# Gate/up and down by one level of Strassen's scheme in a perceiver layer

**Trace summary.** The page is one execution under the profiler, slowest core; times in us unless marked ns, Lnnn a source line. Parts: engine busy times, 40 slices in busy tenths (PEclk is TensorE's granted clock), DMA queues, the critical chain, the costliest instruction groups (busy, mean ns, idle before and its releaser), DMA issues.

```text
span 801.1 us, 9146 instructions
## 1 busy us (share of the span) xinstructions
PE 752.9 (94%) x3472; PEld 377.9 (47%) x3472; DVE 305.1 (38%) x560; ACT 222.4 (28%) x334; POOL 94.3 (12%) x182
## 2 busy tenths in 40 slices
PE   0749879999999999999999999999999999999997
PEld 0414436788664444444444444444444444444443
DVE  3787878988742223333323222333321010100101
ACT  1869948875331111111111111111110000000000
POOL 0000000003021111111111111111111111111100
PEclk9979989999999999999999999999999999999999
DMA  7989996999989999999988888889888988889500
GB/s 298 423 344 423 421 397 268 421 414 233 213 195 176 157 152 151 151 153 155 152 149 151 152 156 152 149 150 154 154 152 141 159 154 155 152 151 150 126 0 27
DMA packets 35784, 160.84 MB, mean 201 GB/s; under 512 B 4784, under 2 KB 5040, under 8 KB 27312
## 3 DMA queue, kind: packets, MB, share of 16 engines
q0 software_dynamic: 24816, 90.71, 64.2%
q1 hardware_dynamic: 10944, 69.79, 21.3%
HBM read 246.47 MB, written 2.10 MB: 310 GB/s over the span
## 4 chain that ended last, share of the span: by engine, by line
PE 89%; DVE 6%; ACT 3%; DMA 1%; issue 1%; SPq 0%; DVEq 0%; ACTq 0%
PE bank L423 48%; PE bank L463 24%; PE bank L367 9%; PE bank L316 4%; PE bank L370 3%; ACT q L504 2%; PE bank L309 1%; DVE stats L642 1%; DVE conv L706 1%; DMA small<-in_x_zp 1%; DVE X L726 1%; DVE xt L681 1%; ACT q L489 1%; PE bank L405 0%; DVE L L660 0%
## 5 line engine op out<-in xcount | busy, mean ns | idle before, releaser
L423 PE MATMUL bank<-xt,raw 128*128 128x512 f16 (+1 forms) x1856 | 387.4, 372 | 0.2 <-DVE xt L681 0.2
L423 PEld LDWEIGHTS bank<-xt,raw 128*128 128x128 f16 x1856 | 181.5, 98 | 206.1 <-issue 0.6
L463 PE MATMUL bank<-raw,hid 128*128 128x512 f16 x896 | 193.6, 379 | 0.0
L463 PEld LDWEIGHTS bank<-raw,hid 128*128 128x128 f16 x896 | 87.7, 98 | 105.7
L822 DVE SCALAR_TENSOR_TENSOR xt<-bank,us,xt 128x256 f32<-128x256 f32 x56 | 27.1, 484 | 176.2 <-ACT xt L597 176.2
L316 PE MATMUL bank<-conv,xt 128*128 128x512 f16 x256 | 61.6, 405 | 18.5 <-DVE conv L706 18.5
L884 DVE TENSOR_TENSOR L<-bank,L 128x512 f32<-128x512 f32 (+1 forms) x9 | 5.6, 631 | 180.0 <-PE bank L463 180.0
L597 ACT ACTIVATE xt<-bank,us 128x256 f32<-128x256 f32 x56 | 26.6, 476 | 169.2 <-PE bank L423 169.2
L504 ACT ACTIVATE q<-raw,small 128x2048 uint8<-128x2048 f32 x32 | 64.0, 2088 | 0.1
L595 ACT ACTIVATE xt<-bank 128x256 f32<-128x256 f32 x56 | 21.5, 384 | 141.3 <-PE bank L423 136.7
L316 PEld LDWEIGHTS bank<-conv,xt 128*128 128x128 f16 (+1 forms) x256 | 26.3, 103 | 52.5 <-issue 26.4
(11 more groups left out here) (77 smaller groups left out, 391.4 us busy)
## 6 DMA issues: line engine op xcount, KB each, us to landing
raw<-in_ctx SPq DMA_DIRECT2D x32, 1024.0 KB, 10.6
raw<-in_gate POOLq DMA_DIRECT2D x56, 512.0 KB, 5.1
raw<-in_up POOLq DMA_DIRECT2D x56, 512.0 KB, 5.0
raw<-in_down POOLq DMA_DIRECT2D x56, 512.0 KB, 5.0
raw<-in_mask_t SPq DMA_DIRECT2D x16, 1024.0 KB, 11.8
raw<-in_w_t SPq DMA_DIRECT2D x15, 1024.0 KB, 9.7
X<-in_x SPq DMA_DIRECT2D x2, 1024.0 KB, 6.7
out<-X POOLq DMA_DIRECT2D x6, 256.0 KB, 6.6
```

The source lines that it names most:

```text
L423: last = nc.tensor.matmul(bank[2 * j + g][:, :].rearrange("p (h r) -> p h r", h=2)[:, :, rows], w16[:, slot, k * P:(k + 1) * P], xnt[:, k, ...
L463: last = nc.tensor.matmul(bank[2 * q + b][:, :], hid[:, c * 4 + m, h, b * P:(b + 1) * P], w16[:, n % SLOTS, m * BANK:(m + 1) * BANK], star ...
```

**Starting point.**

| what | value |
|---|---|
| three timed executions, median | 802.75 us |
| the profiled execution, its own time | 803.06 us |
| its span in the profile | 801.1 us |
| TensorE matmul busy | 752.9 us, 94% |
| VectorE busy | 305.1 us, 38% |
| ScalarE busy | 222.4 us, 28% |
| GpSimd busy | 94.3 us, 12% |
| share of the chain that ended last | TensorE 89%; its line for gate/up 48%, for down 24% |
| a 512 KB weight load, issue to landing | 5.0 us |
| HBM read | 246.47 MB |

**Reference program.**

```python
# x (2, 128, 2048), ctx (2, 2048, 2048), float32
def _L0_xattn_ref(x1, x2, x1_scale, x1_zp, x2_scale, x2_zp):      # stage 1
    return jnp.matmul(fake_quant(x1, x1_scale, x1_zp), fake_quant(x2, x2_scale, x2_zp))

def _L0_attn_ref(data, weight, mask):                             # stage 2, 2048 x 2048
    block_mask = mask.reshape(nb, 32, kb, 32).astype(jnp.float32).sum(axis=(1, 3)) > 0
    ...
    return jnp.einsum('bsk,nk->bsn', data, weight * elem_mask)

def _L0_ffn_ref(x, gate_t, up_t, down_t, gate_s, up_s, down_s):   # stage 3, the one that changes
    # x 256 x 2048; gate_t, up_t (7168, 2048), down_t (2048, 7168): int32, values -1, 0, 1
    gate_out = x_flat @ (gate_t.astype(jnp.float32) * gate_s[:, None]).T
    up_out = x_flat @ (up_t.astype(jnp.float32) * up_s[:, None]).T
    hidden = jax.nn.silu(gate_out) * up_out
    return hidden @ (down_t.astype(jnp.float32) * down_s[:, None]).T

x = x + _L0_xattn_ref(_layernorm(x), ctx, ...)
x = x + _L0_attn_ref(_layernorm(x), weight, mask)
x = x + _L0_ffn_ref(_layernorm(x), gate_t, up_t, down_t, gate_s, up_s, down_s)
```

**Modification.** The product of gate (or up) is cut in two by two blocks: the outputs in halves of 28 tiles, the inputs in halves of 8, and the rows in the two batch rows; down likewise. Seven products of combined blocks are formed where eight of plain blocks were. The weight combinations T1 to T4 (float16, 128 partitions by 4096 elements) are made on VectorE, the last in place of T1. The combinations of activations are made once for x and once for each group of hidden tiles. A step of gate/up is now a "quad": two tiles from each half of gate and of up, 14 quads, with four buffers of 1 MB in float16, one for each block of weights. A matmul of gate/up has 256 moving columns (one block of rows, high and low). Down takes eight steps, six with buffers of 1 MB and two with half as much.

```diff
--- before.py
+++ after.py
...
@@ -31,12 +31,17 @@
...
+QUADS = HALF // 2
+GROUP = [range(0, 8), range(8, 16), range(16, 24), range(24, 28)]
+DOWN = [(0, 0), (0, 1), (0, 2), (0, 3), (1, 3), (1, 0), (1, 1), (1, 2)]
+A11, A12, A22, S1, S2, S3, S4 = range(7)
+B11, B21, B12, B22, T1, T2 = range(6)
 
 
...
+        u2, u3, u4 = (t[:, 0:4, :].rearrange("p a r -> p (a r)") if n == 0 else t[:, 4:8, :].rearrange("p a r -> p (a r)")
+                      for t, n in ((sum_a, 0), (sum_a, 1), (sum_b, 0)))
...
+        def w_block(x, p):
+            return ring[:, x, :].rearrange("p (a g k c) -> p a g k c", a=2, g=2, k=KH)[:, p, :, :, :]
+
+        q_bank = [[bank[0], bank[1]], [bank[6], bank[7]]]
+        p_bank = [bank[2], bank[3]]
+        t_bank = [bank[4], bank[5]]
+
+        def down_bank(u, pos):
+            return bank[(7 * u + pos) % 8]
+
+        def done(n):
+
+            return 2 * n + 2 if n < QUADS else QUADS + n + 1
+
+        def down_landed(d):
+            return sum(16 * (len(GROUP[j]) // 4) for _, j in DOWN[:d + 1])
+
+        def hid_of(j):
+            return sum(len(GROUP[n]) // 4 for n in range(j + 1))
...
+            def load_quad(n, x):
+                f0, k0 = halves[x]
+                for p in range(2):
+                    for g, src in enumerate((gate, up)):
+                        pool.dma_start(w_block(x, p)[:, g, :, :].rearrange("p k c -> p (k c)"),
+                                       src[f0 + 2 * n + p][:, k0:k0 + D // 2]).then_inc(w_in[x], 16)
+
+            pool.wait_ge(mask_read, 13)
...
+            for n in range(1, QUADS):
+                pool.wait_ge(t1_ready, n)
+                pool.wait_ge(m1_done, done(n - 1))
+                load_quad(n, B11)
+                pool.wait_ge(t4_ready, n)
+                pool.wait_ge(m2_done, done(n - 1))
+                load_quad(n, B21)
+                pool.wait_ge(m7_done, done(n - 1))
+                load_quad(n, B12)
+                pool.wait_ge(t2_ready, n)
+                pool.wait_ge(m3_done, done(n - 1))
+                load_quad(n, B22)
...
+            for d in range(len(DOWN)):
+                n = QUADS + d
+                pool.wait_ge(t1_ready, n)
+                pool.wait_ge(m1_done, done(n - 1))
+                load_down(d, B11)
+                pool.wait_ge(t4_ready, n)
+                pool.wait_ge(m2_done, done(n - 1))
+                load_down(d, B21)
+                pool.wait_ge(m7_done, done(n - 1))
+                load_down(d, B12)
+                pool.wait_ge(t2_ready, n)
+                pool.wait_ge(m3_done, done(n - 1))
+                load_down(d, B22)
+                if d == 2:
+                    pool.wait_ge(hid_ready, hid_of(3))
+                    pool.dma_start(down_scale[:, :], down_s.partition_broadcast(P)).then_inc(down_s_in, 16)
+
...
+            def product(p, c, x, to, first, signal):
+                for g in range(2):
+                    for k in range(KH):
+                        last = nc.tensor.matmul(to[:, g * 2 * P:(g + 1) * 2 * P], w_block(x, p)[:, g, k, :],
+                                                xc[:, c, k, :, :].rearrange("p h r -> p (h r)"),
+                                                start=first and g == 0 and k == 0, stop=k == KH - 1,
+                                                skip_group_check=True)
+                last.then_inc(signal, 1)
+
+            for n in range(QUADS):
+                pe.wait_ge(w_in[B11], 64 * (n + 1))
+                for p in range(2):
+                    if n == 0 and p == 0:
+                        pe.wait_ge(xlo_ready, 2)
+                    if n > 1:
+                        pe.wait_ge(c21_ready, 2 * (n - 2) + p + 1)
+                    elif n == 1:
+                        pe.wait_ge(combo_ready[A22], p + 1)
+                    product(p, A11, B11, q_bank[n % 2][p], True, m1_done)
+                pe.wait_ge(w_in[B21], 64 * (n + 1))
+                for p in range(2):
+                    if n == 0 and p == 0:
+                        pe.wait_ge(xlo_ready, 4)
+                    if n == 0 and p == 1:
+                        transposes(1, 4, 3)
+                    if n > 0:
+                        pe.wait_ge(c11_ready, 2 * (n - 1) + p + 1)
+                    product(p, A12, B21, p_bank[p], True, m2_done)
+                pe.wait_ge(t1_ready, n + 1)
+                for p in range(2):
+                    if n == 0:
+                        pe.wait_ge(combo_ready[S1], 2)
+                        pe.wait_ge(x21_copied, 2)
+                    else:
+                        pe.wait_ge(c12_ready, 2 * (n - 1) + p + 1)
+                    product(p, S1, T1, t_bank[p], True, m5_done)
+                pe.wait_ge(t2_ready, n + 1)
+                for p in range(2):
+                    if n == 0:
+                        pe.wait_ge(combo_ready[S2], 1)
+                    pe.wait_ge(c11_part, 2 * n + p + 1)
+                    product(p, S2, T2, q_bank[n % 2][p], False, m6_done)
+                pe.wait_ge(t3_ready, n + 1)
+                for p in range(2):
+                    if n == 0:
+                        pe.wait_ge(combo_ready[S3], 1)
+                    pe.wait_ge(c12_part, 2 * n + p + 1)
+                    product(p, S3, B12, q_bank[n % 2][p], False, m7_done)
+                for p in range(2):
+                    if n == 0:
+                        pe.wait_ge(combo_ready[S4], 1)
+                    pe.wait_ge(m5_part, 2 * n + p + 1)
+                    product(p, S4, B22, t_bank[p], False, m3_done)
+                pe.wait_ge(t4_ready, n + 1)
+                for p in range(2):
+                    if n == 0:
+                        pe.wait_ge(combo_ready[A22], 2)
+                    pe.wait_ge(c22_part, 2 * n + p + 1)
+                    product(p, A22, T1, q_bank[n % 2][p], False, m4_done)
+
+            def down_product(d, pos, c, x, signal):
+                u, j = DOWN[d]
+                n_f = len(GROUP[j])
+                for t in range(n_f):
+                    for h in range(2):
+                        last = nc.tensor.matmul(down_bank(u, pos)[:, :], hid[j][:, t, c, h, :],
+                                                ring[:, x, t * BANK:(t + 1) * BANK],
+                                                start=d % 4 == 0 and t == 0 and h == 0,
+                                                stop=d % 4 == 3 and t == n_f - 1 and h == 1, skip_group_check=True)
+                last.then_inc(signal, 1)
+
+            for d, (u, j) in enumerate(DOWN):
+                n = QUADS + d
+                if u == 0:
+                    pe.wait_ge(hid_ready, hid_of(j))
+                pe.wait_ge(down_in[B11], down_landed(d))
+                down_product(d, 0, A11, B11, m1_done)
+                pe.wait_ge(down_in[B21], down_landed(d))
+                if d == 4:
+                    pe.wait_ge(m1_copied, 1)
+                down_product(d, 1, A12, B21, m2_done)
+                pe.wait_ge(t1_ready, n + 1)
+                if d == 0:
+                    pe.wait_ge(c11_ready, 2 * QUADS)
+                if d == 4:
+                    pe.wait_ge(down_step, 1)
+                down_product(d, 2, S1, T1, m5_done)
+                pe.wait_ge(t2_ready, n + 1)
+                if d == 4:
+                    pe.wait_ge(down_step, 5)
+                down_product(d, 3, S2, T2, m6_done)
+                pe.wait_ge(t3_ready, n + 1)
+                if d == 0:
+                    pe.wait_ge(c12_ready, 2 * QUADS)
+                down_product(d, 4, S3, B12, m7_done)
+                if d == 4:
+                    pe.wait_ge(down_step, 6)
+                down_product(d, 5, S4, B22, m3_done)
+                pe.wait_ge(t4_ready, n + 1)
...
+            def quad_tile(q, p):
+                return quad[:, q, p, :, :, :].rearrange("p g h r -> p (g h r)")
+
+            def silu_half(n, i, p):
+                gate_part = quad[:, 2 * i:2 * i + 2, p, 0, 0, :]
+                act.wait_ge(merged1 if i == 0 else merged2, 2 * n + 2)
+                f = i * HALF + 2 * n + p
+                nc.scalar.activation(gate_part, gate_part, ACT.Silu,
+                                     scale=gs[:, f:f + 1]).then_inc(silu1 if i == 0 else silu2, 1)
+
...
+            for n in range(QUADS):
+                for p in range(2):
+                    act.wait_ge(m1_done, 2 * n + p + 1)
+                    if n > 0:
+                        act.wait_ge(h1_ready, 2 * (n - 1) + p + 1)
+                    nc.scalar.activation(quad_tile(0, p), q_bank[n % 2][p][:, :], ACT.Copy).then_inc(c11_part, 1)
+                for p in range(2):
+                    act.wait_ge(m5_done, 2 * n + p + 1)
+                    if n > 0:
+                        act.wait_ge(c22_ready, n)
+                    nc.scalar.activation(m5[:, p, :], t_bank[p][:, :], ACT.Copy).then_inc(m5_part, 1)
+                for p in range(2):
+                    act.wait_ge(m6_done, 2 * n + p + 1)
+                    if n > 0:
```

(191 more changed lines are left out.)

355 lines of the change are left out of this document (210 added, 145 removed).

**Forecast.** It took loops of weight loads and VectorE combinations to bound the steps, 27 us a gate/up quad against 25.3 of matmuls. 802.75 - 8 (gate/up) - 13 (down) + 8 (start and end) = 790 us, range 764 to 830.

**Outcome.** The kernel now needs 4.6% more time.

The kernel with the change took 839.22 us, median of four executions (838.18 to 839.84), against 802.69 us before on the same chip: a ratio of 1.0456 (95% interval 1.0438 to 1.0474). The prediction was 790 us, in a range of 764 to 830 us. The profiled execution spans 838.1 us, where it was 801.1 us.

What follows compares the result with a forecast made beforehand.

Steps and rivals of the forecast that it cites:

- The loop: Gate/up quad: three loads 14.8 us, latency 2.5, T2, T3, T4 at 2.6 each, C11 about 2; 27 us against 25.3 of matmuls.
- the rate of the loads: Gate/up weight loads: a saturated queue writes 213 GB/s, so 1.05 MB takes 4.9 us and three loads 14.8.
- "milder" way to the other side: Loads of 2 KB rows below 213 GB/s, or VectorE and GpSimd interfering: 2 us a quad, 818 us; no separate chance.
- the second term: Down: loop 25 us against 24.2 of matmuls, about 177 us, plus 4 for late hidden combinations; 13 us below before.
- The start and the end: Gate/up's start gains copies and sums of x, about 6 us; the end gains 1 or 2 us.
- The strongest rival: Float16 subtractions one element at a time, 4.9 us each: quad loop 34 us, down's 32, about 930 us; no separate chance.
- Matmuls: TensorE: 256 columns cost 0.113 us, 512 cost 0.216; seven products take 355 us in gate/up, 169 in down, 57 less.

**Why the prediction was wrong.**

The forecast was 790 us, 13 less than before, and 839.2 were measured. By stage it had gate/up 2 us shorter (8 less from its rounds, 6 more at its start), down 13 shorter and the end 2 longer. Measured were gate/up 28.8, down 4.2 and the end 3.9 us longer. So the forecast missed some 31 us in gate/up, 17 in down and 2 in the end.

**The main cause of the measured time.** The change has one set of four weight buffers where the kernel before had 16 slots that were loaded again one by one. A step of gate/up (a quad) needs four blocks of weights. Three of them stand in GpSimd's queue behind T4 of the last quad, and T2 of the next needs the last of the three. Loads and combinations take turns: 20.4 us of loads and then 9.0 us on VectorE, 29.3 us a quad, while the matmuls of a quad are 24.3. Both halves of that turn were taken out alone: with an eighth of gate/up's loads the kernel took 774.9 us, with an eighth of the combinations and all the loads 776.8 us, against 839.2. Either one fits under the matmuls; in series they don't. So the loop through the buffers costs 62 to 64 us, 61 of them inside gate/up, and turns a gain into a loss. The fewer matmuls alone would pay: both of these kernels are 26 to 28 us below before. Each leaves out one half of the turn, and none was run that keeps both and lets them overlap, with a second set of buffers for one; that such a kernel would reach 775 us is not shown.

**The loop was foreseen, and its shape was right.** The prediction named three loads, a latency, three combinations of weights (T2, T3, T4) and the addition for one block of the output (C11), and put the round at 27 us. With a layout in which the rows are whole two rounds measured 27.3 and 27.0 us. In part that is luck: the loads took 18.4 us where the forecast had 17.3, and the work on VectorE 8.9 where it had 9.8.

**The term that failed first: the rate of the loads.** I took 213 GB/s from a stretch in which the queue of before was full, and so 17.3 us for three blocks with the latency. Before, a row was 8 KB read in one piece; with the change it is 4 KB read with a gap of 4 KB behind it, in twice as many DMAs. The three blocks took 20.4 us: while the DMA engines were full they were written at 169 GB/s, where down's loads in the same kernel, whose rows are whole, reached 214. With whole rows in half as many DMAs the kernel took 809.3 us, 30 us less; with the rows as short as in the change and as many DMAs, but without the gaps, 819.2 us. So 20 of the 30 us are the gaps; the other 10 go with the shorter row or with twice the number of DMAs, which no run tells apart. The prediction had these loads as a "milder" way to the other side, 2 us a quad and 818 us in all. The 2 us were right, 29.3 against 27.1; with the 17 us missed in down they make 835 of the 839. They should have been in the sum, because the profile gave no row for such a load and the loop was what bound the quad. The Trainium skill ("DMA: Bandwidth & Descriptors", Specifications) asks for at least 512 bytes in a transfer at line rate, which these rows have many times over; by that rule the shorter row would have cost nothing. That row says nothing of gaps, and the measurement decides: 839.2 us with the gaps, 819.2 without.

**Down was the second term.** The sum had 13 us less, down took 4.2 us more. The forecast was a loop of 25 us a step against 24.2 us of matmuls, half of that in the fourth and the fifth step, and 4 us for hidden values that come late. From the first matmul of each step to that of the next (the eighth to its last) the trace has 29.4, 25.5, 27.1, 15.5, 19.7, 29.6, 25.3 and 25.4 us. The last two are the loop as forecast; the first and the third to the sixth are longer. With an eighth of down's loads the same steps took 25.5, 25.5, 25.1, 12.1, 20.0, 24.2, 24.2 and 24.0 us, and down 180.4, so the waits for bytes cost 17 us in all, most of it in steps one, three, four and six. That 180.4 is 13 below before, the figure forecast, is luck: that kernel has hardly any loads to wait for, and it has a wait in the fifth step that the forecast did not have.

Two of these waits can be named. The load of down's scales waited 22.8 us for the hidden values in GpSimd's queue, ahead of the loads of the fourth step, and TensorE ran dry; with that load moved behind them down was 4.7 us shorter. And T1 of the fifth step waits for the output sums on VectorE (5.6 us with the change, still 4.9 us with hardly any loads).

**The start and the end.** The forecast was 6 us for the chain of sums of x and 1 or 2 for the end. The first quad took 34.9 us (214.5 to 249.4), 10.6 more than its 24.3 us of matmuls, but only 1.8 more than a round of 27.1 and the 6 us would make. The end is 3.9 us longer. Of these, 0.8 us are between the last matmul and the end of VectorE's last addition (2.6 us where it was 1.8); the other 3.1 lie behind that (5.8 where it was 2.7), and what fills them isn't shown.

**The strongest rival did not come.** The float16 combinations run at the packed rate: 4096 elements in 2.29 us, 1.8 a nanosecond, and not at the 4.9 us of the rival, nor quite the 2.6 us of the sum. The Trainium skill ("VectorE: DVE Perf Modes", Mode 2×_1P) has two 16-bit results a cycle for tensor_tensor; the trace agrees, 2.29 us beside an estimate of 2.13 us by that page's 0.96 GHz.

**Matmuls.** A matmul of 256 columns was taken at 0.113 us from 128 of them in several short runs, where the last one of each run counts in full; where nothing waits, 461 of them fill 50 us, 0.108 each. That error went the other way, 14 us for gate/up, and made no difference, since the loop was longer than the matmuls.

**What to carry to other kernels.**

Before trading matmuls for combinations of weights, look at what the combinations do to the buffers: an operand that must be combined before it is used, and kept until it has been combined again, ties load and VectorE into one loop, and that loop is to be held against the matmul time of one step, stage by stage. Price each load in it by a row with the same row length and the same gaps, and if the profile has none, widen the range by what a slower one would cost times the number of rounds. In a queue that also carries loads, a wait for something late holds back all that stands behind it.

**What the runs showed of the hardware.**

The rate of the DMAs that convert int32 to float16 was not one and the same when the DMA engines were full. The lines show such stretches (the last columns are the granted clock, the share of the DMA engines and the GB/s written): gate/up of the change, where 4 KB are read at a pitch of 8 KB; the same with the pitch closed to 4 KB; the same with rows of 8 KB read in one piece in half as many DMAs; and down of the change, whose rows are 8 KB too.

```profile
420.00:436.00 16.00, 13.91 (x128) 12.22 (x125) 7.31 (x9) 3.47 (x7) 5.07 (x10) 1.00 1.05 169
...
409.00:424.00 15.00, 14.50 (x133) 12.75 (x131) 7.28 (x9) 3.49 (x7) 5.66 (x11) 1.00 1.04 188
...
405.00:419.00 14.00, 13.33 (x123) 11.71 (x122) 7.85 (x10) 2.90 (x6) 1.75 (x4) 1.00 1.04 209
...
800.00:808.00 8.00, 8.00 (x39) 3.61 (x38) 0.36 (x1) 0.03 (x1) 3.21 (x6) 1.00 1.07 214
```

Between the first and the second only the pitch differs; between the second and the third the length of the row and the number of DMAs differ together. The round of a quad was 29.3, 27.8 and 27.3 us in the first three. The full queue of the kernel before, with 8 KB read in one piece, wrote 213 GB/s at a share of 1.07.

TensorE's clock fell in some of the quads after the gap before M5, the product that waits for T1, and in the quad looked at here it cost nothing. Stretches of the kernel with the change, one in each of two quads, the granted clock third from the end:

```profile
377.00:380.00 3.00, 3.00 (x18) 2.21 (x17) 0.33 (x1) 1.61 (x3) 1.95 (x4) 0.57 1.01 168
...
318.00:321.00 3.00, 3.00 (x30) 2.70 (x28) 0.39 (x1) 1.68 (x3) 2.02 (x4) 1.00 0.98 159
```

The matmuls of M5 and of M6, which waits for T2, in the quad with the clock near its lower level, 1.2 GHz, for a while (376.60 us), in the timeline of the kernel with the change:

```profile
376.60 5.33 PE L519 MATMUL bank<-xc,ring 128*128 128x256 f16 x32 [2.33 <-DVE ring L1023]
382.46 3.67 PE L519 MATMUL bank<-xc,ring 128*128 128x256 f16 x32 [0.53 <-DVE ring L1027]
```

And in the quad with the clock at 2.4 GHz (317.66 us):

```profile
317.66 3.67 PE L519 MATMUL bank<-xc,ring 128*128 128x256 f16 x32 [2.29 <-DVE ring L1023]
323.39 3.67 PE L519 MATMUL bank<-xc,ring 128*128 128x256 f16 x32 [2.07 <-DVE ring L1027]
```

After gaps of 2.33 and 2.29 us, M5 took 5.33 us in the one and 3.67 us in the other; M6 began 5.9 and 5.7 us after M5 all the same, since it waited for T2 in both, and the slower clock only filled the wait. Where TensorE had stood longer it did cost: in down, after a wait of 5.6 us for T1 of the fifth step, the granted clock was 0.50 from 738 to 742 us, and 24 matmuls on the chain took 7.2 us where 0.216 us each makes 5.2.
